# The order of residual additions, weight copies and search steps in a tower kernel's mixer and MLP

## The edit

In the MLP, `add_group` moves ahead of `high_part` in the tile that follows (in `j % HC == HC - 1`) on VectorE; the copies and low halves of the weights move ahead of that tile's search steps on both engines; the bias reduction moves to the next tile. In the mixer's steps with h = 1 the last search slot moves behind the copies on ScalarE and behind the low halves and the bias on VectorE.

```diff
 # ScalarE, mixer_step
-                shrink(9)
+                if h == 0:
+                    shrink(9)
                 if front:
                     take_swapped(p + 1)
                 if h == 1:
                     act_weights(act, u, 0, u, MIX_W_BANK)
                     act_loads(act, u, True)
+                    shrink(9)
 # ScalarE, mlp_body
                     relu(n, t, 1 - par if turn else par)
+                    if u is not None and j == WEIGHTS_AT:
+                        act_weights(act, u, 1 - par, i, MLP_W_BANK)
                     for s in slots[0:1]:
                         act_shrink(act, unit, s)
                     square(n, t)
...
-                    if u is not None and j == WEIGHTS_AT:
-                        act_weights(act, u, 1 - par, i, MLP_W_BANK)
-                        if follow:
-                            act_loads(act, u, load_next)
+                    if u is not None and j == WEIGHTS_AT and follow:
+                        act_loads(act, u, load_next)
 # VectorE, mixer_step
                 shrink(8)
-                shrink(9)
                 if h == 0:
+                    shrink(9)
                     dve_select(dve, u)
                     dve_norm(dve, u + 1)
                 else:
+                    dve_weights(dve, u, 0, u, MIX_W_BANK)
                     dve_bias(dve, u, 0, u)
-                    dve_weights(dve, u, 0, u, MIX_W_BANK)
+                    shrink(9)
 # VectorE, mlp_body
+                    if j % HC == HC - 1:
+                        s = j // HC
+                        add_group(n + s, pair + s // 2, s % 2)
                     if more or t < TILES:
                         high_part(n, t)
                     if quant and j == CLIP_AT:
                         dve_clip(dve, u)
+                    if quant and j == WEIGHTS_AT:
+                        dve_weights(dve, u, 1 - par, i, MLP_W_BANK)
                     for s in slots[0:1]:
                         dve_shrink(dve, unit, s)
...
-                    if quant and j == WEIGHTS_AT:
+                    if quant and j == WEIGHTS_AT + 1:
                         dve_bias(dve, u, 1 - par, i)
-                        dve_weights(dve, u, 1 - par, i, MLP_W_BANK)
-                    if j % HC == HC - 1:
-                        s = j // HC
-                        add_group(n + s, pair + s // 2, s % 2)
```

## The program it belongs to

```python
SHRINKS = np.linspace(0.4, 1.0, 16)
def mse_quant_dequant(w):                      # blocks of 64 along the input
    base = jnp.maximum(amax, 1e-08) / QMAX
    for s in SHRINKS:
        scale = base * s
        deq = jnp.clip(jnp.round(wb / scale), -QMAX, QMAX) * scale
        err = jnp.sum((deq - wb) ** 2, axis=-1, keepdims=True)
        best_err, best_scale = ...
def ffn(x, w_fc, w_proj):
    h = jnp.maximum(x @ wq(w_fc).T, 0.0)
    return (h * h) @ wq(w_proj).T
h = tok(x, table)                              # [16, 512, 512]
h = h + attn(layernorm(h), ...)                # gates, scan, two products
h = h + ffn(layernorm(h), w_fc, w_proj)
```

## Where the time went without the edit

| what | value |
|---|---|
| device time, median of 3 | 1790.26 us (1789.41 to 1791.24) |
| the profiled execution's own time | 1790.75 us |
| its span | 1788.8 us |
| TensorE matmul (PE) busy | 1539.9 us, 86% |
| VectorE (DVE) busy | 1243.8 us, 70% |
| ScalarE (ACT) busy | 1039.8 us, 58% |
| GpSimd (POOL) busy | 828.0 us, 46% |
| 905 to 990 us: PE, DVE, ACT busy, granted clock | 77.05, 66.86, 56.41 us, 0.96 |
| 1585 to 1670 us: PE, DVE, ACT busy, granted clock | 84.58, 24.32, 27.40 us, 1.00 |

### Profiler output for the unedited kernel

One profiled execution on the slowest core, in us unless ns is written; L12 is line 12 of the kernel. 1 busy time (PEld: TensorE's weight loads), 2 busy tenths in 40 slices (PEclk: granted clock), 3 DMA queues, 4 the chain that ended last, 5 costly groups with the idle time before them and its releaser, 6 DMA issues.

```text
span 1788.8 us, 20340 instructions
## 1 busy us (share of the span) xinstructions
PE 1539.9 (86%) x6397; PEld 716.7 (40%) x6524; DVE 1243.8 (70%) x1707; ACT 1039.8 (58%) x1361; POOL 828.0 (46%) x598
## 2 busy tenths in 40 slices
PE   4776767876699898989898989899889899999998
PEld 3443434432343343434343434343334344444443
DVE  4996979889678787877777877777877753232222
ACT  1866666666557566666666675757575743333332
POOL 4566686744154545353535454444445452222222
PEclk8887989888799999989899999998999999999999
DMA  3023232221143433343434343434343343534343
GB/s 107 2 87 112 88 111 88 85 83 62 42 152 131 153 138 144 153 153 130 153 149 148 155 153 130 153 130 153 129 153 153 141 171 141 178 135 178 145 171 117
DMA packets 59105, 230.56 MB, mean 129 GB/s; under 512 B 6193, under 2 KB 23089, under 8 KB 43185
## 3 DMA queue, kind: packets, MB, share of 16 engines
q1 hardware_dynamic: 40688, 212.12, 31.3%
q10 hardware_dynamic: 16320, 15.73, 2.8%
q0 software_dynamic: 2048, 2.10, 0.6%
HBM read 135.43 MB, written 94.50 MB: 129 GB/s over the span
## 4 chain that ended last, share of the span: by engine, by line
DVE 36%; PE 30%; issue 15%; ACT 12%; POOL 4%; ACTq 1%; DVEq 1%; DMA 0%; SPq 0%; POOLq 0%
DVE q_dif L359 11%; DVE err L364 7%; ACT q_left L308 6%; PE bank L849 5%; PE bank L850 5%; PE bank L853 5%; DVE res L1273 4%; ACT mix L1047 3%; PE bank L839 2%; PE bank L838 2%; PE bank L837 2%; ACT q_dif L313 2%; PE bank L820 2%; PE bank L822 2%; PE bank L821 2%
## 5 line engine op out<-in xcount | busy, mean ns | idle before, releaser
L639 POOL TENSOR_TENSOR g_lo<-mix,g_hi 128x512 bf16<-128x512 f32 x256 | 424.2, 1657 | 778.5 <-DVE g_hi L1266 778.5
L313 ACT ACTIVATE q_dif<-q_dif,neg_top 128x1024 f32<-128x1024 f32 x256 | 293.7, 1147 | 238.1 <-DVE q_dif L359 235.7
L849 PE MATMUL bank<-pj_w,g_hi 128*128 128x512 bf16 x1006 | 387.8, 386 | 51.1 <-DVE res L1273 48.7
L1266 DVE TENSOR_SCALAR g_hi<-mix 128x512 bf16<-128x512 f32 x256 | 120.3, 470 | 418.2 <-ACT mix L1047 416.7
L850 PE MATMUL bank<-pj_w,g_hi 128*128 128x512 bf16 x1024 | 393.8, 385 | 1.4 <-issue 0.6
L1042 ACT ACTIVATE mix<-bank,c_bias 128x512 f32<-128x512 f32 x256 | 174.4, 681 | 323.8 <-PE bank L839 323.7
L359 DVE SCALAR_TENSOR_TENSOR q_dif<-q_left,w_norm 128x1024 f32<-128x1024 uint8 x256 | 332.2, 1298 | 1.8
L364 DVE TENSOR_REDUCE err<-q_dif 128x16 f32<-128x1024 f32 x256 | 309.3, 1210 | 0.0
L308 ACT ACTIVATE q_left<-w_norm,q_max 128x1024 uint8<-128x1024 f32 x256 | 289.2, 1135 | 19.1 <-DVE w_norm L351 19.1
L853 PE MATMUL bank<-pj_w,g_lo 128*128 128x512 bf16 x983 | 289.0, 381 | 1.5
L849 PEld LDWEIGHTS bank<-pj_w,g_hi 128*128 128x128 bf16 x1024 | 101.1, 99 | 202.1 <-issue 62.2
(11 more groups left out here) (160 smaller groups left out, 1977.5 us busy)
## 6 DMA issues: line engine op xcount, KB each, us to landing
acc_dram<-res SPq DMA_DIRECT2D x62, 1026.0 KB, 5.1
res<-acc_dram SPq DMA_DIRECT2D x62, 1026.0 KB, 5.6
x_sb<-x_dram SPq DMA_DIRECT2D x62, 768.0 KB, 6.8
out<-res SPq DMA_DIRECT2D x16, 1024.0 KB, 4.3
x_dram<-x_sb SPq DMA_DIRECT2D x16, 768.0 KB, 4.1
w_next<-w_fc ACTq DMA_DIRECT2D x15, 256.0 KB, 3.6
w_next<-w_proj ACTq DMA_DIRECT2D x15, 256.0 KB, 4.2
w_raw<-w_fc ACTq DMA_DIRECT2D x15, 256.0 KB, 2.8
```

Of the source, the lines that this page charges most:

```text
L313: act.activation(q_dif[:, s % RING, :], q_dif[:, s % RING, :], ACT.Square, bias=neg_top[:, s:s + 1]).then_inc(q_sq_ready, 1)
L639: pool.tensor_tensor(g_lo[:, j % GR, :], act_g[:, j % GR, :], g_hi[:, j % GR, :], ALU.subtract).then_inc(g_lo_ready, 1)
L849: pe.matmul(bank[O_BANK + k][:], ghi, w_h, start=(c == 0), stop=False)
```

## Timing with the edit

| | before | after |
|---|---|---|
| device time, median of 4 | 1790.39 us (1789.41 to 1791.24) | 1761.35 us (1760.49 to 1762.99) |
| span of the profiled execution | 1788.8 us | 1758.6 us |
| mean granted clock | 0.935 | 0.956 |

The account below looks back on a forecast made before the run. No engine was taken as full: TensorE, ScalarE and VectorE wait for each other in turn. Additions 2.5 and weights 1.5 make 4 us a body, 48 us in all, plus perhaps 5 us from the mixer: 1738 us, between 1700 and 1780.

Parts of the forecast that it names:

- That the waits would go: Searching MLP bodies: additions fit VectorE's 2.77 us idle ahead of the cast; little of TensorE's low-half wait remains.
- 2.5 us a body kept from the additions, 30 us in all: Searching MLP bodies: of 4.4 us a body TensorE waits for residual additions, 2.5 us reach the end.
- ScalarE's total wait for TensorE: Searching MLP: only part of ScalarE's idle time is waiting for TensorE, 88.1 us, 11 us a body.
- 1.5 us a body from the weights, 18 us in all: Searching MLP bodies: of 5.6 us a body from the weights' wait and half rate, 1.5 us reach the end.
- the half rate of 2.5 us: Projection's 12 matmuls after the low-half wait: 0.43 us each against 0.22, 2.5 us more a body; it should go.
- some 2 us of loop: Copies and low halves now stand inside the search step, square, cast loop and cost it about 2 us a body.
- 5 us from the end of the mixer: End of the mixer: three search steps leave the path to the first projection, perhaps 5 us.
- The fear that an addition in front would hold VectorE for TensorE's last bank: MLP: casts and search steps come late, loop grows 1 us a body more than given back: 1802 us; slower 0.11.

## Review

### Why the prediction was right or wrong

**The main cause of the measured outcome.** The kernel got 29 us faster (1790.39 to 1761.35 us) from two sources. The mixer's part, run alone, gave 10.4 us. The residual additions put ahead of the cast, run alone, gave 14.3 us. The MLP's copies and low halves of the weights, run alone, cost 26.5 us, and on top of the other two brought some 3 us, which lies within the two measurements' intervals. A body is four sequences of the MLP with a weight search beside them; in the last body of a phase, the turning one, TensorE computes two projections behind the weights, in the ordinary ones one. That the gain was no larger is mainly because TensorE does not set the length of an ordinary body. ScalarE and VectorE hand each tile round a loop (square of the tile, its cast, difference of a candidate, the difference's square, the next candidate, square of the next tile) of 4.33 us in a tile with one search step. Three measurements show it. With 3.45 us of TensorE's work a body left out, the body kept its length (84.57 against 84.59 us). With the additions alone moved, one body ran its projection at half rate and another at the full rate, and they took 84.88 and 84.87 us. With the same instructions ordered so that 1.13 us of VectorE's work stood inside the loop, the body took 94.20 us. So of some 10 us of waits and half rate that TensorE lost in an ordinary body, 0.7 us reached the end.

**That the waits would go: right, but a part of the reason did not hold.** It was forecast that the additions would fit VectorE's idle time ahead of the cast and that little would be left of the wait for the low halves. Between 700 and 1400 us the first wait fell from 34.9 to 0.6 us and the second from 24.7 to 3.2 us. The idle time of 2.77 us was read at one tile, the one numbered 7 in the body. At tile 11 VectorE had none: the cast there already followed the low halves without a pause, and with the addition in front it came late.

**2.5 us a body kept from the additions, 30 us in all: the direction right, the size twice too large.** Alone they brought 14.3 us. An ordinary body fell by 0.4 us (85.31 to 84.87), a turning one by 3.3 us (88.79 to 85.46). Of the 3.3 us the clock in the projections is worth about 0.9 us, going by the kernel with additions and mixer moved: its turning body took 86.43 us with most of them at half rate and 85.49 with none. The rest was not taken apart. With them alone three places in an ordinary body got shorter by 2.6 us together: from tile 8 to 9, where ScalarE stood waiting for TensorE (6.03 to 4.75 us), from tile 2 to 4 (7.40 to 6.70) and from 12 to 13 (7.86 to 7.19). Most of that was lost again: 1.7 us from tile 10 to 12, where the addition found VectorE without idle time (9.62 to 11.35), and 0.4 us behind tile 9. ScalarE's total wait for TensorE (88.1 us in 700 us) was taken as a bound for the gain, and much of it was slack: as it fell to 48.6 us with the additions alone, ScalarE's wait for VectorE's difference rose from 119.7 to 169.8 us.

**1.5 us a body from the weights, 18 us in all: the step that failed.** The prediction took the wait of 3.1 us and the half rate of 2.5 us as belonging to the weights, set some 2 us of loop against these 5.6 us, kept 1.5 us and added it to the additions' share. The parts do not add. With the weights part alone an ordinary body grew to 88.75 us, because TensorE, let go by the weights, waited 5.08 us for the next addition instead, and ran at half rate behind that. With the additions alone the wait for the weights stayed (23.2 us between 700 and 1400 us, 24.7 before), and whether half rate followed it made no difference to the body's length; so an ordinary body's length hung on neither. The some 3 us that the weights part brought on top of the others are, by the timelines and not by a run of its own, the bias reduction's: it left the place between the casts of tiles 10 and 11, where VectorE has no pause, and that spacing fell by 0.59 us, of which the one before it took 0.3 us back. What the low halves cost inside the loop was foreseen (the spacing at their tile grew by 1.14 us with them alone). The half rate was also overrated in number: in the kernel before it covered the whole projection in six of the eleven bodies between 500 and 1450 us and a part of it in the other five. And the low halves came 2.84 us earlier behind the cast of their tile (3.79 to 0.95 us), not 2.3, as the forecast counted the search step and left out the bias reduction.

**5 us from the end of the mixer: the mechanism right, the size too small.** The mixer's part alone brought 10.4 us (8 to 14 by the interval). TensorE's wait for the first weights fell from 13.33 us to 4.96, 8.4 us and not 5, for three search steps (2.46 us each in the loop of those steps) and the bias reduction (0.6 us) left its path. The rest lies in the earlier steps of the mixer, where the traces of one and the same mixer differ by 3 to 5 us. The steps put off ran while TensorE computed the first projections.

**The fear that an addition in front would hold VectorE for TensorE's last bank: it does, and it cost nothing.** VectorE waited 50.2 us for that bank in the kernel after and 4.1 us before, but only from 1426 us on, as the search ends, some 2.7 us a sequence. There TensorE sets the time (84.58 of 85 us busy in the kernel before), and phase 3 took 304.1 us before and after. Between 700 and 1400 us, with the search, there was no such wait.

**Range and sum.** The forecast of 1738 us had 53 us of gain (30 + 18 + 5); 29 came. 1761.35 lies inside 1700 to 1780 by the width of the range and because one error was of the other sign: the additions and the weights together were put at 48 us and gave 17 to 19, the mixer was put at 5 us and gave 10.

The Trainium skill, "Perfetto Trace Analysis", section "Identifying the Most-Contended Engine", says to optimize the engine with the highest occupancy first, while it warns that TensorE's busy share is a poor measure of how close a kernel is to its limit. The trace bears the warning out: TensorE is busiest at 87%, and in the ordinary bodies it was not the engine to relieve. VectorE, with 71% the highest of the others, is one of the loop's two engines. The same page, section "Tensor Engine Instruction (MATMUL, LD_WEIGHTS)", states that ScalarE, VectorE and GpSimd execute strictly in order. The trace agrees: with two independent instructions on VectorE swapped, a tile took 1.19 us more, and VectorE idled 1.13 us more.

### What to carry to other kernels

When two engines pass a tile back and forth, write down the loop and its length before counting a third engine's waits: a wait is worth only what it adds to the loop, and a short operation moved into the loop costs its full length even on an engine that is idle for over a third of the loop (1.64 of 4.33 us here). Work that nothing in the loop waits for belongs directly ahead of an operation that the engine has to wait for anyway, and that idle time is to be looked up at every place where the work will stand: of the four additions in a body here one had enough of it ahead of its cast. Parts of a change that each remove a wait of one engine need not add: here moving the weights brought some 3 us or cost 26 us, by whether the additions that came next had been moved too.

### What the runs showed of the hardware

TensorE's rate after a wait did not follow from the length of that wait. Behind 3.11 us of waiting, in the kernel before, 12 matmuls of 512 columns started 0.43 us apart, the lower level of the clock (1.2 GHz). With the additions alone moved, such matmuls started 0.22 us apart, the full level (2.4 GHz), behind a wait of 3.22 us at 959.24 us, and 0.43 us apart behind one of 3.23 us at 1214.46 us. The wait ahead of that one does not tell the two apart either: in both cases it was 2.29 us long and had ended 13.6 us earlier. Nor does the sum of the waits of over 0.7 us. In the kernel before they were 1.27, 2.99 and 3.11 us in the body that ends with the projection at 970.34 us, at half rate; with the additions moved they were 0.92, 1.14, 1.49, 1.14, 2.29 and 3.22 us in the body that ends at 959.24 us, at the full rate. In the changed kernel a few stretches at half rate remain, behind a wait of 2.26 us for the low half of a projected group at 956.30 us for example, and the mean granted clock rose from 0.935 to 0.956. The two spacings agree with what the Trainium skill, "TensorE: Matmul & The Clock Gate", section "Wait — 56ns, not 53.3ns?", gives for 512 columns, 426.7 ns at the low clock and 215.7 ns at the full one. What exactly lets the clock fall was not isolated here.
